# Two stages of attention: the product with the values in two halves, and the finish of a group moved into the next group's turning

## The chip, the core and the metric

The kernel runs on one core of a Trainium2 chip. The metric is the device time of one execution in microseconds (us). All times below are us unless said otherwise. The engines are TensorE (PE; its weight loads are PEld), VectorE (DVE), ScalarE (ACT), GpSimd (POOL) and the DMA queues, of which SyncE (SP) issues nearly all.

## The reference

A token array `x` of 4 x 512 x 128 passes four layers, each on the layer-normed or plain `x` and added back with a gate: cross attention with one head, a quantised feed-forward layer, cross attention with 16 heads of 8 against 154 context tokens, and a mixture of four attention experts. The change touches the last two:

```python
# 16-head cross attention
scores = jnp.einsum('bqhd,bkhd->bhqk', q, k) * scale
weights = jax.nn.softmax(scores, axis=-1)
out = jnp.einsum('bhqk,bkhd->bqhd', weights, v).reshape(B, Lq, D)
return out @ w_o + b_o
# experts: for each e, the tokens whose top-2 experts contain e, of each batch
att = jnp.einsum('bqhd,bkhd->bhqk', q, k) * sm_scale
att = jax.nn.softmax(jnp.where(validg[:, None, None, :], att, -1e9), axis=-1)
y = jnp.einsum('bhqk,bkhd->bqhd', att, v).reshape(b, s, d) @ wo[e] + bo[e]
out = out.at[bidx, order].add(wg[..., None] * y)
```

## The kernel before

The two stages share one scheme. A **group** is one batch in the cross attention (4 groups) and one pair of batch and expert in the mixture (16 groups, run in order of their number of 128-token tiles). The data at hand give five groups of one tile, five of two, two of three and four of four; the program has a loop body and a last body for each number (`group(v, last)`), and chooses at run time.

For a group, TensorE's `attend` goes through **blocks**: 128 keys of four heads. A block has `banks` banks of scores, 4 for three and four tiles, 2 for two, 1 for one; a **turn** of the loop treats two banks. In each turn TensorE computes the transposed scores (`scores`, L838) into one of three PSUM slots of two banks, then two banks of scores of the *next* group in the other orientation (`max_pair`, L789), of which VectorE takes the row maxima (L1577). ScalarE takes the exponential of the scores from PSUM into the buffer `PB` (L1290). The three slots turn round: the scores of turn x+2 wait for the maximum of turn x, the maxima of turn x+1 for the exponential of turn x. When all banks of a block have their exponential, `av` (L852) multiplies by the values `V4` for its four heads, in four matmuls of up to 512 columns in fp32, which end up in four strips of bank 4 or 5; ScalarE copies them out once for four heads (L1279, semaphore `o_free`). With three and four tiles, and in the cross attention, one `av` follows every second turn; with two tiles, every turn.

After the last block comes the **turn-over** of the group, here called its turning: `turn_out` (L886) transposes the output tile by tile into banks 6 and 7, VectorE's `normalise_out` (L1606 to L1611) divides by the sums and frees the bank (`t_free`); `turn_maxima` (L893) transposes the split maxima of the next group, which go through ScalarE (L1272) and a DMA (L406) into the query ring. Then TensorE prepares the group three ahead (`expert_prepare`, L1048 to L1064; `context_prepare`, L926 and L929), **finishes** this group (`finish`: in the experts L938, a matmul with a one-hot matrix `GT` that puts each row back at its token; L942 in the cross attention), waits for ScalarE's copy (`keep_tokens`, L1304), and projects (`project_out`, L950). VectorE adds the result into X (`add_out`, L1619). The finish uses bank 6, the projection bank 7.

GpSimd's order in the experts matters: for group g it waits for the finish of group g-1 (`u_full`), builds the one-hots of g (`one_hot_back`, L642 to L647), waits for all products of g and copies the values of g+1 into `V4` (`values`, L571), and then splits the queries and keys of group g+3 (`split_group`, L539 to L543), which SyncE sends into the rings (`fill`, L400 to L403).

All orders are written out by hand, one program for each engine, tied by counting semaphores.

## Time and profile before

| | us |
|---|---|
| median of three runs | 1190.42 |
| the three runs | 1189.68, 1190.42, 1200.28 |
| the profiled execution | 1200.37 |
| its span in the trace | 1198.7 |
| TensorE matmul busy | 803.0 (67%) |
| VectorE busy | 623.1 (52%) |
| ScalarE busy | 458.3 (38%) |
| GpSimd busy | 186.8 (16%) |
| chain that ended last, by engine | PE 47%, ACT 15%, issue 14%, DVE 11%, DMA 5% |

The table is read from the page of the profile. "Busy" is the time in which an engine executes instructions that the profile counts; "issue" is time in which an engine waited for nothing that the profile shows. The cross attention fills the stretch from about 283 to 441, the experts that from about 520 to 1193.

### The profile page before, as it was taken

The numbers are of one execution on the slowest core, as the hardware profiler recorded it, in microseconds if no ns is written. First come the engines' busy times: TensorE is split into PE (matmuls) and PEld (weight loads), VectorE is DVE, ScalarE is ACT, GpSimd is POOL, SyncE is SP. The second block draws the span as 40 slices with busy tenths as digits, with TensorE's granted clock in tenths as the row PEclk, the third lists the DMA queues.
The fourth block names the chain that finished last, engine by engine and source line by source line (L and its number), as shares of the span: only waits on it lengthen the run. The fifth ranks groups of instructions, "written<-read, shape, count | busy, mean of one in ns | idle before, by whom it ended". The sixth has DMA issues, their size and how long they took to land.

```text
span 1198.7 us, 18243 instructions
## 1 busy us (share of the span) xinstructions
PE 803.0 (67%) x4531; PEld 388.8 (32%) x4567; DVE 623.1 (52%) x1133; ACT 458.3 (38%) x626; POOL 186.8 (16%) x223
## 2 busy tenths in 40 slices
PE   4675604436788743557737888758796878878775
PEld 2453204222333323444424444323323223232212
DVE  6325895353343236554345656547585764757501
ACT  1211751104455432122214444405351644636473
POOL 7000000100100010023222223303212204020200
PEclk9955856557898886556768889869997999999998
DMA  2000000244130100111332333314150502200001
GB/s 76 1 0 1 0 0 1 23 41 44 17 26 2 28 1 10 24 38 26 41 33 34 35 34 39 38 23 43 25 49 8 53 2 33 26 2 0 2 1 37
DMA packets 49509, 27.39 MB, mean 23 GB/s; under 512 B 16757, under 2 KB 49310, under 8 KB 49438
## 3 DMA queue, kind: packets, MB, share of 16 engines
q1 hardware_dynamic: 47989, 26.04, 17.8%
q8 instruction: 44, 0.72, 0.3%
q10 hardware_dynamic: 1449, 0.40, 0.1%
q14 instruction: 27, 0.22, 0.1%
HBM read 5.30 MB, written 1.05 MB: 5 GB/s over the span
## 4 chain that ended last, share of the span: by engine, by line
PE 47%; ACT 15%; issue 14%; DVE 11%; DMA 5%; SPq 4%; DVEq 3%; POOLq 1%; POOL 1%; ACTq 0%
PE bank L852 12%; ACT arena L1290 10%; PE bank L838 8%; PE bank L789 7%; DMA KS<-arena 3%; PE bank L938 3%; PE bank L1048 3%; PE bank L950 2%; PE bank L757 2%; SPq L400 2%; PE bank L886 2%; SPq L401 2%; DVE arena L1577 2%; DVE arena L1387 1%; DMA QS<-arena 1%
## 5 line engine op out<-in xcount | busy, mean ns | idle before, releaser
L1577 DVE TENSOR_REDUCE arena<-bank 128x2 f32<-128x1024 f32 (+4 forms) x290 | 310.2, 1085 | 123.7 <-PE bank L789 118.1
L1290 ACT ACTIVATE arena<-bank 128x1024 f32<-128x1024 f32 (+1 forms) x290 | 280.5, 990 | 200.3 <-PE bank L838 185.3
L789 PE MATMUL bank<-KS,QS 125*128 (+2 forms) x848 | 177.1, 315 | 70.5 <-ACT arena L1290 35.9
L838 PE MATMUL bank<-QS,KS 128*128 (+1 forms) x690 | 171.8, 345 | 21.1 <-DMA QS<-arena 10.1
L852 PE MATMUL bank<-arena 128*9 128x512 f32 (+3 forms) x1440 | 156.0, 512 | 29.9 <-ACT arena L1290 24.4
L789 PEld LDWEIGHTS bank<-KS,QS 125*128 (+1 forms) x848 | 82.3, 103 | 165.8 <-issue 125.4
L838 PEld LDWEIGHTS bank<-QS,KS 128*128 (+1 forms) x720 | 58.9, 99 | 158.4 <-issue 130.2
L886 PE MATMUL bank<-ident,arena 128*128 128x128 f32 x212 | 34.9, 307 | 50.3 <-issue 29.2
L1606 DVE RECIPROCAL arena<-bank 128x16 f32<-128x16 f32 x53 | 13.4, 252 | 106.1 <-PE bank L886 106.1
L539 POOL TENSOR_TENSOR arena<-arena 128x256 f32<-128x256 f32 (+1 forms) x27 | 24.9, 921 | 278.0 <-ACT arena L1256 278.0
L1048 PE MATMUL bank<-arena 128*128 128x128 bf16 (+3 forms) x188 | 44.6, 399 | 32.0 <-issue 32.0
L571 POOL COPY arena<-arena 128x576 f32 (+1 forms) x20 | 13.9, 694 | 322.3 <-PE bank L852 313.1
L1272 ACT COPY arena<-bank 48x512 bf16<-48x512 bf16 x21 | 12.1, 578 | 128.7 <-PE bank L893 128.7
L767 PE MATMUL bank<-arena 128*128 128x128 f32 x96 | 13.4, 311 | 54.8 <-DVE arena L1485 54.8
L852 PEld LDWEIGHTS bank<-arena 128*9 128x9 f32 x1440 | 23.1, 89 | 78.7 <-ACT arena L1290 48.3
L886 PEld LDWEIGHTS bank<-ident,arena 128*128 128x128 f32 x212 | 25.4, 154 | 67.3 <-issue 56.8
L1619 DVE SCALAR_TENSOR_TENSOR X<-bank,gates,X 128x512 f32 (+1 forms) x20 | 14.9, 747 | 61.0 <-PE bank L950 34.9
L938 PE MATMUL bank<-arena 128*128 128x512 f32 x74 | 41.9, 702 | 5.6 <-DVE arena L1611 2.9
L1279 ACT COPY arena<-bank 128x512 f32<-128x512 f32 (+3 forms) x80 | 34.5, 439 | 18.5 <-PE bank L852 18.5
L1261 ACT COPY arena<-bank 128x512 f32<-128x512 f32 (+1 forms) x20 | 9.6, 479 | 83.2 <-PE bank L1048 78.2
L1821 DVE TENSOR_SCALAR arena<-arena 128x512 bf16<-128x512 f16 x64 | 31.6, 553 | 16.2 <-issue 16.2
L1048 PEld LDWEIGHTS bank<-arena 128*128 x192 | 22.8, 121 | 50.5 <-issue 43.0
(250 smaller groups left out, 972.8 us busy)
## 6 DMA issues: line engine op xcount, KB each, us to landing
QS<-arena SPq DMA_DIRECT2D x48, 128.0 KB
KS<-arena SPq DMA_DIRECT2D x24, 128.0 KB
QS<-arena SPq DMA_DIRECT2D x30, 64.0 KB
KS<-arena SPq DMA_DIRECT2D x30, 64.0 KB
QS<-arena SPq DMA_DIRECT2D x12, 96.0 KB
KS<-arena SPq DMA_DIRECT2D x12, 96.0 KB
Wraw<-in_L_ffn_wq_dram SPq DMA_DIRECT2D x17, 64.0 KB, 1.8
Wraw<-in_L_ffn_wk_dram SPq DMA_DIRECT2D x17, 64.0 KB, 1.9
```

The costliest lines, as they stand in the source:

```text
L400: sp.dma_start(QS3[i * HD:(i + 1) * HD, :, bass.ds(slot, n)], qp[:, a, 0:n]).then_inc(fill_loaded, 16)
L539: nc.gpsimd.tensor_tensor(v, v, p[:, 0, :], ALU.subtract)
L789: t = nc.tensor.matmul(ring[max_slot(j)][:, b, jj * (512 // mh):jj * (512 // mh) + n], QS[0:MAXR, bass.ds(at + (h * HS + qt * P), P)], KS[ ...
L838: t = nc.tensor.matmul(ring[score_slot(x)][:, b, jj * N:(jj + 1) * N], KS[:, bass.ds(at + (h * HS + kt * P), P)], QS[:, bass.ds(at + h * H ...
L852: t = nc.tensor.matmul(bank[4 + cp % 2][32 * j:32 * j + VW, 0:N], V4[:, kt, h * VW:(h + 1) * VW], PB[m % 2][:, j * N:(j + 1) * N], start=( ...
L886: t = nc.tensor.transpose(bank[6 + q % 2][:, c * P:(c + 1) * P], Osb[:, c, q * P:(q + 1) * P], ident[:, :])
L938: t = nc.tensor.matmul(bank[6][:, :], ON[:, q, :], GT[:, q, :], start=(q == 0), stop=(q == tq - 1))
L1048: h = nc.tensor.matmul(bank[2][:, 0:n], xr[:, bass.ds(pe.snap(b4 + (r * NT + t)), 1), :].rearrange("p n d -> p (n d)"), G[:, t, 0:n], star ...
L1279: nc.scalar.copy(Osb[:, c, 0:N], bank[4 + c % 2][:, 0:N]).then_inc(o_free, 1)
L1290: nc.scalar.activation(to, ring[score_slot(x)][:, :, 0:hp * N], ACT.Exp).then_inc(s_free, 1)
L1577: nc.vector.tensor_reduce(mrun[:, at:at + 2 * mh].rearrange("p (b j) -> p b j", b=2), ring[max_slot(j)][:, :, :].rearrange("p b (j k) -> p ...
L1821: h = nc.vector.tensor_scalar(G[:, t, :], iota16, posm[:, t, bass.ds(which, 1)], None, ALU.is_equal)
```

## The change

Two things are done together.

**The product in halves.** For groups with four banks to a block (three and four tiles, and the cross attention), `av` is split by columns into two parts. Part 0 goes at the turn at which the whole product stood, part 1 one turn later. Each part has the same four weight loads. The count `av_done` rises after part 1. Groups of one and two tiles keep one part.

**The finish.** A group's finish and projection move from its own turning to that of the next group. The turning of a group now is: finish of tile 0 of the last group, the maxima of the next group, turning of tile 0, finish of tile 1, turning of tile 1, and so on; then the projection of the last group; then the preparation. Finish and projection both use bank 4. Since the last group may have fewer tiles, the program holds one version of `turn_out` for each possible number, and chooses by the register `t_last`. The first group has no finish within its turning, and after the last group of each stage a finish and a projection stand alone. In the cross attention and in the experts, ScalarE's `keep_tokens` and VectorE's `add_out` move along, ahead of their parts of the preparation. GpSimd's and SyncE's programs are not changed. The first use of slot 2 in a group waits for `t_free` in place of `x_added`; the first product waits for `x_added`.

```diff
-                def av(m):
+                parts = 2 if banks == 4 else 1
+
+                def av(step):
+                    m, part = step // parts, step % parts
                     cp, kt = m // tk, m % tk
+                    lo, hi = part * N // parts, (part + 1) * N // parts
                     if m == 0:
-                        pe.wait_ge(v4_full, groups + 1)
+                        pe.wait_ge(v4_full, begun + 1)
+                        wait_count(pe, x_added, n_g, 1)
...
-                        t = nc.tensor.matmul(bank[4 + cp % 2][32 * j:32 * j + VW, 0:N], V4[:, kt, h * VW:(h + 1) * VW],
-                                             PB[m % 2][:, j * N:(j + 1) * N], start=(kt == 0), stop=(kt == tk - 1),
+                        t = nc.tensor.matmul(bank[4 + cp % 2][32 * j:32 * j + VW, lo:hi], V4[:, kt, h * VW:(h + 1) * VW],
+                                             PB[m % 2][:, j * N + lo:j * N + hi], start=(kt == 0 and part == 0), stop=(kt == tk - 1),
                                              skip_group_check=True)
-                    t.then_inc(av_done, 1)
+                    if part == parts - 1:
+                        t.then_inc(av_done, 1)
...
-                    while m < 4 * tk and last_pair(m, banks) < x:
-                        av(m)
-                        m += 1
+                    while step < 4 * tk * parts and last_pair(step // parts, banks) + step % parts < x:
+                        av(step)
+                        step += 1
...
+            def finish(q, tq, expert):
+                if expert:
+                    t = nc.tensor.matmul(bank[4][:, :], ON[:, q, :], GT[:, q, :], start=(q == 0), stop=(q == tq - 1))
+                else:
+                    t = nc.tensor.transpose(bank[4][:, q * P:(q + 1) * P], ON[:, q, :], ident[:, :])
+                if q == tq - 1:
+                    t.then_inc(u_full, 1)
+
+            def finish_ready(tq, expert):
+                pe.wait_ge(o_free, pe.snap(n_c) + 1)
+                pe.wait_ge(t_free, pe.snap(n_t) + 2)
+                wait_count(pe, x_added, n_g, 1)
+                if expert:
+                    pe.reg_add(n_e, n_e, tq)
+                    wait_count(pe, gt_built, n_e)
+
+            def turn_out(tq, last_tq, expert, next_maxima=True):
+                if last_tq:
+                    finish_ready(last_tq, expert)
+                    finish(0, last_tq, expert)
+                if next_maxima:
+                    wait_count(pe, s_free, n_s)
+                    wait_count(pe, m_free, n_m)
+                    turn_maxima()
                 pe.wait_ge(o_free, pe.snap(n_c) + 2)
-                wait_count(pe, u_kept, n_g, 1)
-                wait_count(pe, x_added, n_g, 1)
                 for q in range(tq):
+                    if 0 < q < last_tq:
+                        finish(q, last_tq, expert)
...
             def group(v, last):
...
-                turn_out(v)
-                wait_count(pe, m_free, n_m)
-                turn_maxima()
+                for w in range(v + 1):
+                    with pe.If(pe.snap(t_last) == w):
+                        turn_out(v, w, True)
+                with pe.If(this > 0):
+                    project_last()
                 with pe.If(this < NG - 3):
                     prepare_sized(group_at((this + 3) % NG), tiles((this + 3) % NG), v)
-                finish(this, v, True)
-                project_out(pe.snap(group_at(this) % E), True)
+                pe.reg_mov(t_last, v)
+                pe.reg_mov(e_last, pe.snap(group_at(this) % E))
...
+            for w in range(1, TB + 1):
+                with pe.If(pe.snap(t_last) == w):
+                    finish_all(w, True)
+            project_last()
```

How it moves the instructions of TensorE, in the loop body of a four-tile group. Within `attend`, before (L789 is the maxima, L838 the scores, L852 the product of 9 output rows by 512 columns for four heads):

```order
L789 MATMUL bank<-KS,QS 128x512
L852 MATMUL bank<-arena 9x512 x4
L826 REGISTER_ALU
L838 ISA
L838 MATMUL bank<-QS,KS 128x512
L838 ISA
L838 MATMUL bank<-QS,KS 128x512
L824 REGISTER_ALU
L789 ISA
L789 MATMUL bank<-KS,QS 128x512
L789 ISA
L789 MATMUL bank<-KS,QS 128x512
```

Two turns later the product stands again; between them there is a turn without one. The same place in the changed kernel, where the lines are L790, L839 and L860:

```order
L860 MATMUL bank<-arena 9x256 x4
L827 REGISTER_ALU
L839 ISA
L839 MATMUL bank<-QS,KS 128x512
L839 ISA
L839 MATMUL bank<-QS,KS 128x512
L825 REGISTER_ALU
L790 ISA
L790 MATMUL bank<-KS,QS 128x512
L790 ISA
L790 MATMUL bank<-KS,QS 128x512
L860 MATMUL bank<-arena 9x256 x4
```

Every turn now has a product over 256 columns. The turning of a four-tile group before (L886 turns a tile of the output, L893 the maxima; preparation, finish and projection come behind):

```order
L886 MATMUL bank<-ident,arena 128x128 x4
L883 REGISTER_ALU
L886 MATMUL bank<-ident,arena 128x128 x4
L883 REGISTER_ALU
L886 MATMUL bank<-ident,arena 128x128 x4
L883 REGISTER_ALU
L886 MATMUL bank<-ident,arena 128x128 x4
L369 ISA
L891 REGISTER_ALU
L893 MATMUL bank<-arena 48x128 x4
```

And in the changed kernel, in the version for a last group of four tiles (L890 is the finish of one tile, L928 the maxima, L921 a tile of the output):

```order
L890 MATMUL bank<-arena 128x512
L369 ISA
L926 REGISTER_ALU
L928 MATMUL bank<-arena 48x128 x4
L914 ISA
L918 REGISTER_ALU
L921 MATMUL bank<-ident,arena 128x128 x4
L890 MATMUL bank<-arena 128x512
L918 REGISTER_ALU
L921 MATMUL bank<-ident,arena 128x128 x4
L890 MATMUL bank<-arena 128x512
```

The maxima moved to the front, and the four finishes of the last group stand one ahead of each tile.

## Rows read from the trace of the kernel before

**Rows 1.** Timeline, a four-tile group: start, length, engine, line, operation, [idle before <-releaser].
```profile
1049.78 0.60 PE L838 MATMUL bank<-QS,KS 128*128 x2
...
1050.42 1.97 ACT L1290 ACTIVATE arena<-bank 128x1024 f32<-128x1024 f32 x2 [1.35 <-PE bank L838]
...
1051.58 0.60 PE L789 MATMUL bank<-KS,QS 125*128 x2 [0.33 <-ACT arena L1290]
...
1052.11 1.05 PE L852 MATMUL bank<-arena 128*9 128x512 f32 x8
...
1053.09 0.60 PE L838 MATMUL bank<-QS,KS 128*128 x2
```

**Rows 2.** Timeline of TensorE, a two-tile group.
```profile
705.92 0.61 PE L838 MATMUL bank<-QS,KS 128*128 x4
...
706.90 0.62 PE L852 MATMUL bank<-arena 128*9 128x256 f32 x8
707.45 0.61 PE L838 MATMUL bank<-QS,KS 128*128 x4
```

**Rows 3.** Timeline, second batch of the cross attention.
```profile
340.48 0.64 PE L789 MATMUL bank<-KS,QS 125*128 x4 [0.51 <-ACT arena L1290]
...
341.05 1.05 PE L852 MATMUL bank<-arena 128*9 128x512 f32 x8
...
347.85 1.05 PE L852 MATMUL bank<-arena 128*9 128x512 f32 x8
```

**Rows 4.** Timeline, the last group of four tiles, which has no maxima beside it.
```profile
1161.90 1.05 PE L852 MATMUL bank<-arena 128*9 128x512 f32 x8 [0.68 <-ACT arena L1290]
...
1164.60 1.05 PE L852 MATMUL bank<-arena 128*9 128x512 f32 x8 [0.68 <-ACT arena L1290]
```

**Rows 5.** Timeline of TensorE, a three-tile group.
```profile
822.28 0.83 PE L852 MATMUL bank<-arena 128*9 128x384 f32 x8
...
824.96 0.83 PE L852 MATMUL bank<-arena 128*9 128x384 f32 x8
```

**Rows 6.** Timeline, end of a four-tile group without preparation; first row: a group earlier.
```profile
996.56 3.60 PE L938 MATMUL bank<-arena 128*128 128x512 f32 x8
...
1056.21 0.66 POOL L571 COPY arena<-arena 128x576 f32 x1 [44.45 <-PE bank L852]
...
1057.00 0.23 DVE L1597 TENSOR_TENSOR arena<-arena 128x64 bf16<-128x64 f32 x1
...
1061.59 5.39 PE L938 MATMUL bank<-arena 128*128 128x512 f32 x8 [0.97 <-DVE arena L1611]
...
1067.58 1.56 POOL L644 TENSOR_SCALAR arena<-arena 128x512 f32<-128x512 f16 x1 [0.17 <-issue]
...
1069.12 4.64 POOL L647 TENSOR_SCALAR arena<-arena 128x512 f32<-128x512 f16 x3
...
1069.27 0.38 PE L838 MATMUL bank<-QS,KS 128*128 x1 [0.30 <-issue]
...
1072.46 1.05 PE L852 MATMUL bank<-arena 128*9 128x512 f32 x8
```

**Rows 7.** Timeline, end of a preparation in a two-tile group.
```profile
694.01 1.06 PE L1064 MATMUL bank<-arena 128*128 x4
...
695.40 0.69 DVE L1844 TENSOR_TENSOR arena<-bank,arena 128x512 f32 x1 [1.67 <-PE bank L1064]
...
697.14 1.69 DVE L1821 TENSOR_SCALAR arena<-arena 128x512 bf16<-128x512 f16 x4 [1.05 <-issue]
```

**Rows 8.** Timeline: last product of the first batch, first scores of the second.
```profile
309.58 1.04 PE L852 MATMUL bank<-arena 128*9 128x512 f32 x8 [0.84 <-ACT arena L1290]
...
325.28 0.63 PE L838 MATMUL bank<-QS,KS 128*128 x1 [0.33 <-issue]
```

**Rows 9.** The page's table of DMA queues; the chain of waits (start, length, what).
```profile
q8 instruction: 44, 0.72, 0.3%
...
618.70 13.40 issue
```

More of the change, by code:

```diff
@@ L1374, in _ @@
                 act.nop()
+            keep_tokens()
         @block.vector
@@ L1883, in group @@
                 normalise_out(v, dve.snap((this % 4) * 8 + TB))
-                batch = dve.snap(group_at(this) // E)
+                with dve.If(this > 0):
+                    add_last()
+                dve.reg_mov(b_last, dve.snap(group_at(this) // E))
                 with dve.If(this < NG - 3):
```

82 lines of the change are left out of this document (48 added, 34 removed).

## The prediction

> **What bounds the kernel now.** The chain of waits has TensorE at its head, and the busy table says why that isn't enough: TensorE is two thirds busy, so what counts is the order in which it waits. I read the timeline next, for one steady stretch of each kind of group, then the turns between groups.
>
> In a group of four tiles with the next group's maxima under way, TensorE issues scores (L838), maxima (L789), scores, maxima, product with the values (L852), and again. Scores start at 1049.78, the next even scores at 1053.09: 3.31 us for one block of keys and four heads, which is two turns of the loop [rows 1]. The loop that closes is: exponential from its start to the maxima it lets go, 1.16 (1050.42 to 1051.58); maxima to product 0.53; product to scores 0.98; scores to exponential 0.64. Sum 3.31, the whole period. The odd exponential lies beside it. So the undivided product stands wholly on the path. In groups of two tiles nothing waits: a turn is 1.53 (705.92 to 707.45), of which the product over 256 columns is 0.55 [rows 2].
>
> The cross attention has the same loop at 3.40 (6.80 for two blocks), with 0.57 from maxima to product [rows 3]. Without maxima (the last batch, the last group) a block is 2.70 [rows 4]; with three tiles it is 2.68, the product lasting 0.83 of it [rows 5]. Between groups lie the turns; the two late ones without a preparation are simplest: from the split of the maxima (1057.23) to the first product of the next group (1072.46) is 15.2, of which the finish is 5.39, and ScalarE's copy of it and the projection 2.3 more, until the scores at 1069.27 [rows 6].
>
> **Part one: the product in halves.** Columns stay the same, weight loads double. Two halves of 256 cost 2 x 0.55 = 1.10 on TensorE against 0.98, so it works 0.12 more per block, and one half leaves the closed loop.
> - Four tiles, maxima beside: the loop becomes 1.16 + 0.53 + 0.55 + 0.64 = 2.88 for two turns. TensorE's own work is now that of the two-tile groups, the same columns per turn: 1.53, so 3.06. The larger holds: 3.06, a gain of 0.25 for each of 3 groups x 15 inner blocks, **11.3**. VectorE's maximum (about 1.3 of each turn) would hide.
> - Cross attention: loop 1.16 + 0.57 + 0.55 + 0.64 = 2.92, TensorE at most 3.06. I take 2.97, nearer the loop because its maxima have only 154 keys: 0.43 x 3 x 7, **9.0**.
> - Without maxima: product, odd scores, exponential: 0.55 + 0.64 + 1.16 = 2.35 against 2.70: 0.35 x (7 + 15), **7.7**.
> - Three tiles: half of 384 columns by the same rule (half and 0.06) takes 0.33 off; in one of the two groups VectorE's 512-wide maxima allow less, so 0.25 x 22, **5.5**.
>
> Sum 33.5. Bounds: TensorE may not reach 3.06 (a conflict each turn gives back the 0.12 and more: 20), or the loop alone decides everywhere (2.88: 42).
>
> **Part two: the finish inside the next turning.** Every group now finishes the group before it, and the maxima are turned first.
> - Two late turns without preparation. Between split and finish lay 4.4, of which the maxima and three tiles take about 2.0 when nothing waits; three finishes at 0.9 (3.60 for four, where TensorE had been busy) make 2.7. The full sum stands at about 1061.9, and scores could start at 1064.0 instead of 1069.27. But GpSimd waits for that sum before it builds the next one-hots, and the copy of the values is queued behind them in its order. Before, that copy came at 1056.21, long ahead of the sum [rows 6]. Now it is sum, 0.5, one-hots 6.2 (1067.58 to 1073.76), copy 0.7: 1069.4. The first product, at 1072.46 before, waits for it: gain 2.9 each, **5.9**. This is the wait that takes the place of the one removed.
> - Turns with a preparation (13 of experts). The finish and its copy leave, but they had covered two things: keeping queries, keys and values after the last projection (VectorE's values end at 696.09 against 695.07, so about 1.1, for the group's head waits for the newest count), and VectorE's one-hots, which end 3.8 after that projection (697.14 + 1.69) [rows 7]. The next scores can come 1.1 after it, but their maxima's slots come free only when VectorE is there. Against that, part of the finish (the first product) fits the wait for the last output copy. Net 0.3 for one tile, 0.5 for two, 1 for three, 2 for the one turn of four: 1.5 + 2.5 + 2 + 2 = **8.0**.
> - Cross attention: the first turn has no finish and no projection (15.7 before [rows 8]); about 4.3 goes. The next two gain the waits around the finish, 2.5 each. The stage's end then has two projections one after the other and must wait for the first to be added: it loses 5. Net **4.3**.
> - The end: the last group's finish is bare as before, but its one-hots can be built only after the sum before it, which now falls into the same turn: 6.2 + 0.5 behind that sum. It loses **6.5**.
> - Code. TensorE's program grows by a fifth or so. Each group chooses its turning among up to five variants by the size of the last. Passing over large unexecuted variants is dear when the code is met for the first time: 13.40 after the last one-tile group [rows 9], over some three blocks of code, so 4.5 a block. One more block is crossed after the last three-tile group: **4** lost. In loops already run, a return costs little: 0.30 of issue before the scores at 1069.27 [rows 6]. I charge 0.2 for each of 15 turns, **3** lost. Ends: 0 and 20.
>
> Part two nets 5.9 + 8.0 + 4.3 - 6.5 - 4 - 3 = 4.7. Ends: -15 (the preparation turns lose 1 each and the branches 0.5) and +20 (TensorE keeps its full clock through the turns, as the two finishes of 5.39 and 3.60 for the same work show it can matter).
>
> Together 38. The profiled execution took 1200.4 around its span of 1198.7, so it would take 1162. The median of the runs is 10 lower, 1190.4 (they fall at 1190 and 1200), and I put the forecast against that: **1152**.
>
> A rule against this change. The row of the instruction queue shows 44 packets, 0.72 MB, 16 KB each [rows 9], and the loop return at 0.30 shows no refetch for a body that the program's text puts at about five such packets. The Trainium skill, page "Runtime: NRT & Kernel Launch", section "Instruction fetch mechanics", says that only two 16 KiB pages are held and that a taken branch beyond them forces a fetch. By it each pass through a larger loop would pay, before as after; the trace disagrees for this body. Whether six packets still fit, no row shows.
>
> **The rivals.**
> - *Both as worked out*: 1152, chance 0.50.
> - *The turns give the gain back*: the preparation turns expose ScalarE and VectorE by 1.5 more each, 13 x 1.5 = 20. For it: [rows 7]. Time 1172. Chance 0.17.
> - *A warm TensorE*: turns filled with finishes keep the full clock, so preparations and projections run faster too. Part two then gives 20: 1137. Chance 0.17. For it: the finish of four tiles at 5.39 against 3.60 [rows 6]; against it: the waits for semaphores stay.
> - *Halves don't shorten the loop*, because the half goes where the scores wait anyway: only part two remains, 1186. Chance 0.09. The sum 3.31 with no remainder speaks against it.
> - *Branches decide, slower*: the choice of a turning passes over 37 smaller variants (5 x 1 + 5 x 2 + 2 x 3 + 4 x 4). If each costs a fetch as after the one-tile groups, or if the larger body of the four-tile loop (six packets) no longer stays loaded, the gain of 38 is gone from 1.0 each; at 2.0 each the time is 1152 + 74 = 1226. The return at 0.30 speaks against it. Chance 0.07. By the page's rule named above the fetch would be paid here at every pass.
>
> **How the numbers follow.** A measurement of this kernel tells about 1% from no change, that is 1178.5 and 1202.3. Forecast, give-back and warm TensorE lie below 1178.5: 0.84. The halves that do nothing, and a little of the give-back, lie within: 0.09. Slower: 0.07. The range of 1130 to 1176 holds the give-back at 1172, the warm case with 7 to spare for bounds of part one, and leaves out 0.16 and some tails.
>
> **What would show each step.** In a four-tile group, two scores of equal parity 3.05 apart with no wait of TensorE for ScalarE, and the product in groups of four records at 256 columns; cross attention 2.97; last group 2.35. The late turns: GpSimd's copy of the values as the releaser of the first product, about 12 after the split. The last stretch: a wait of TensorE for GpSimd before the final finish. The instruction queue: about 54 packets if nothing is refetched; many more is the slower rival. The forecast is wrong if TensorE shows waits in each turn of the four-tile groups, if issue time before the turning exceeds 1, or if the granted clock falls in the steady stretches.

## The result, and the profile after

The changed kernel takes 1176.69 us (median of four runs, 1175.57 to 1178.55), the kernel before in the same comparison 1194.24 (1189.68 to 1200.28): ratio **0.9864**, 95% interval 0.9816 to 0.9911, so clear of 1 but less than 2% apart. It is faster by 17.6, where 38 were forecast, and 0.7 outside the range. From the page of the profile after:

```profile
span 1173.8 us, 20463 instructions
...
PE 818.8 (70%) x5482; PEld 394.8 (34%) x5527; DVE 626.9 (53%) x1133; ACT 468.0 (40%) x626; POOL 186.0 (16%) x223
...
q8 instruction: 53, 0.87, 0.3%
...
PE 52%; issue 14%; DVE 11%; ACT 8%; DMA 5%; SPq 4%; DVEq 3%; POOLq 2%; POOL 1%; ACTq 0%
```

ScalarE's share of the chain has gone from 15% to 8%: the exponential's loop no longer closes over the product. Issue is 14% as before. The instruction queue carried 53 packets, against 44 in [rows 9].

Four stretches of TensorE's timeline answer to [rows 1, 3, 4, 5] (start, length, engine, line, operation): four tiles, cross attention, the last group, three tiles.

```profile
926.10 0.60 PE L839 MATMUL bank<-QS,KS 128*128 x2
...
927.07 0.62 PE L860 MATMUL bank<-arena 128*9 128x256 f32 x8
...
929.14 0.61 PE L839 MATMUL bank<-QS,KS 128*128 x2
```
```profile
330.63 0.61 PE L839 MATMUL bank<-QS,KS 128*128 x2
...
333.61 0.60 PE L839 MATMUL bank<-QS,KS 128*128 x2
```
```profile
1130.49 0.60 PE L839 MATMUL bank<-QS,KS 128*128 x2
...
1132.81 0.60 PE L839 MATMUL bank<-QS,KS 128*128 x2
```
```profile
823.54 0.50 PE L839 MATMUL bank<-QS,KS 128*128 x2
...
826.03 0.50 PE L839 MATMUL bank<-QS,KS 128*128 x2
```

A block takes 3.04 (forecast 3.06), 2.98 (2.97), 2.32 (2.35) and, in the first of the two three-tile groups, 2.49 (2.35), with no wait inside. So the steady loops of part one came as worked out or nearly so, and the loss must be in the turnings and at the groups' heads. There stand three things that the kernel before doesn't have. The head of the first four-tile group, on TensorE and VectorE:

```profile
914.05 0.60 PE L839 MATMUL bank<-QS,KS 128*128 x2 [1.76 <-DVE arena L1897]
...
914.36 3.12 DVE L1874 TENSOR_SCALAR arena<-arena 128x512 bf16<-128x512 f16 x4 [1.05 <-issue]
...
917.40 2.34 DVE L1625 TENSOR_REDUCE arena<-bank 128x2 f32<-128x1024 f32 x2
...
918.75 1.03 PE L839 MATMUL bank<-QS,KS 128*128 x2 [2.20 <-DVE arena L1625]
```

The scores begin 0.3 before VectorE's four one-hots of the preparation. The first maximum, which must free a slot, stands behind them; TensorE waits 2.20 and then runs scores at 1.03 instead of 0.60. The middle of the first three-tile attend, TensorE:

```profile
813.94 0.50 PE L860 MATMUL bank<-arena 128*9 128x192 f32 x5
819.36 0.81 PE L860 MATMUL bank<-arena 128*9 128x192 f32 x3 [4.92 <-issue]
820.11 0.82 PE L839 MATMUL bank<-QS,KS 128*128 x2
```

This is straight-line code, in the middle of four-matmul groups, with nothing to wait for: "issue" for 4.92, then the slower forms again (0.82 for 0.50). The only other trace of its cause is one packet of the instruction queue, which starts at 815.5, 3.9 before the stall ends, while the fills keep the 16 DMA engines 52 to 63% busy; that it is a late fetch is my reading. And the end of the span, TensorE and GpSimd:

```profile
1153.57 1.15 PE L971 MATMUL bank<-arena 128*128 x8 [0.35 <-ACT arena L1348]
...
1154.91 4.64 POOL L647 TENSOR_SCALAR arena<-arena 128x512 f32<-128x512 f16 x3
...
1159.60 5.77 PE L890 MATMUL bank<-arena 128*128 128x512 f32 x8 [4.88 <-POOL arena L647]
```

From the last product (1144.85) to the end of the span are 28.9; before, from 1178.09, 20.6.

### The profile page after: what moved, and what is told of

Read it like the earlier page. It is cut to its first block, busy times and chain, and to the rows that moved or that the text cites. A ratio compares the mean times of both kernels' runs of the same rounds, so it can differ in the third digit from the quotient of the medians.

```text
span 1173.8 us, 20463 instructions
## 1 busy us (share of the span) xinstructions
PE 818.8 (70%) x5482; PEld 394.8 (34%) x5527; DVE 626.9 (53%) x1133; ACT 468.0 (40%) x626; POOL 186.0 (16%) x223
## 3 DMA queue, kind: packets, MB, share of 16 engines
q1 hardware_dynamic: 47989, 26.04, 18.1%
## 4 chain that ended last, share of the span: by engine, by line
PE 52%; issue 14%; DVE 11%; ACT 8%; DMA 5%; SPq 4%; DVEq 3%; POOLq 2%; POOL 1%; ACTq 0%
PE bank L839 12%; PE bank L860 11%; PE bank L790 8%; PE bank L890 4%; DMA KS<-arena 3%; ACT arena L1334 3%; DVE arena L1625 2%; PE bank L757 2%; PE bank L1080 2%; PE bank L971 2%; SPq L400 2%; SPq L401 2%; PE bank L921 2%; DVE arena L1435 2%; DMA QS<-arena 1%
## 5 line engine op out<-in xcount | busy, mean ns | idle before, releaser
L1625 DVE TENSOR_REDUCE arena<-bank 128x2 f32<-128x1024 f32 (+4 forms) x290 | 310.2, 1084 | 119.2 <-PE bank L790 117.1
L1334 ACT ACTIVATE arena<-bank 128x1024 f32<-128x1024 f32 (+1 forms) x290 | 285.1, 990 | 174.9 <-PE bank L839 155.1
L839 PE MATMUL bank<-QS,KS 128*128 (+1 forms) x681 | 180.4, 359 | 59.7 <-issue 24.2
L790 PE MATMUL bank<-KS,QS 125*128 (+2 forms) x848 | 183.7, 325 | 41.0 <-ACT arena L1300 22.4
L860 PE MATMUL bank<-arena 128*9 128x256 f32 (+2 forms) x2400 | 183.3, 385 | 18.3 <-ACT arena L1323 5.5
L790 PEld LDWEIGHTS bank<-KS,QS 125*128 (+1 forms) x848 | 84.6, 105 | 124.2 <-issue 90.2
L839 PEld LDWEIGHTS bank<-QS,KS 128*128 (+1 forms) x720 | 52.6, 100 | 177.4 <-issue 169.0
L860 PEld LDWEIGHTS bank<-arena 128*9 128x9 f32 x2400 | 38.8, 90 | 117.8 <-issue 70.0
L890 PE MATMUL bank<-arena 128*128 128x512 f32 x74 | 48.7, 751 | 38.9 <-issue 24.2
L642 POOL COPY arena<-arena 128x4 f32 x16 | 3.0, 191 | 422.9 <-PE bank L890 422.5
L1080 PE MATMUL bank<-arena 128*128 128x128 bf16 (+3 forms) x188 | 34.8, 329 | 27.1 <-issue 26.8
L921 PE MATMUL bank<-ident,arena 128*128 128x128 f32 x212 | 35.5, 299 | 1.0 <-ACT arena L1323 0.5
L647 POOL TENSOR_SCALAR arena<-arena 128x512 f32<-128x512 f16 x21 | 32.6, 1563 | 0.0
```

Of the source, the lines that this page charges most:

```text
L647: nc.gpsimd.tensor_scalar(GT[:, q, :], iota16, tok4[:, q:q + 1], None, ALU.is_equal).then_inc(gt_built, 1)
L790: t = nc.tensor.matmul(ring[max_slot(j)][:, b, jj * (512 // mh):jj * (512 // mh) + n], QS[0:MAXR, bass.ds(at + (h * HS + qt * P), P)], KS[ ...
L839: t = nc.tensor.matmul(ring[score_slot(x)][:, b, jj * N:(jj + 1) * N], KS[:, bass.ds(at + (h * HS + kt * P), P)], QS[:, bass.ds(at + h * H ...
L860: t = nc.tensor.matmul(bank[4 + cp % 2][32 * j:32 * j + VW, lo:hi], V4[:, kt, h * VW:(h + 1) * VW], PB[m % 2][:, j * N + lo:j * N + hi], s ...
L890: t = nc.tensor.matmul(bank[4][:, :], ON[:, q, :], GT[:, q, :], start=(q == 0), stop=(q == tq - 1))
L921: t = nc.tensor.transpose(bank[6 + q % 2][:, c * P:(c + 1) * P], Osb[:, c, q * P:(q + 1) * P], ident[:, :])
```

## The experiments

Each kernel is timed against the kernel before in its own comparison. That kernel's medians there were 1197.94, 1200.27, 1196.88, 1197.26 and 1194.19, so ratios count, not times. The stages below are each from one profiled execution: "cross" runs from the first scores of the first batch to the first scores of the experts, "end" from the start of the last product to the span's end. Attends are measured from their first scores to the start of their last product. How far one profile can be trusted shows in the row of e6 (below), whose kernel does the same work as the one before: its stages differ from those of the kernel before by 7.6 in cross and 4.1 in four tiles, and by 0.7 or less elsewhere.

| | ratio | cross | one tile | two | three | four | end |
|---|---|---|---|---|---|---|---|
| before | 1 | 239.6 | 123.0 | 170.0 | 114.6 | 250.0 | 20.6 |
| before, with blocks that never run (e6) | 0.997 | 247.2 | 122.9 | 169.5 | 115.3 | 245.9 | 20.7 |
| halves alone (e1) | 0.972 | 233.0 | 119.4 | 168.6 | 112.8 | 230.0 | 19.0 |
| moved finish alone (e2) | 1.007 | 236.5 | 118.5 | 168.7 | 119.9 | 247.1 | 29.7 |
| changed kernel | 0.986 | 225.0 | 115.8 | 170.0 | 122.6 | 230.8 | 28.9 |
| one-hots spread (e5) | 0.975 | 225.7 | 119.2 | 169.6 | 109.7 | 226.2 | 30.0 |
| finish moved in cross attention only (e16) | 0.962 | 225.3 | 116.4 | 168.5 | 117.0 | 232.4 | 20.6 |
| its second run (e16b) | 0.964 | 225.4 | 117.7 | 166.5 | 118.0 | 229.1 | 20.4 |

### Each part alone

**e1_halves**: the kernel before, with the edit of `av` only. 

> The kernel before with the halved product alone; finish and turning as they were. Theory A (the loops shorten as forecast, and the turns between groups ate the rest): 20 to 30 us under the kernel before, that is about 1166 to 1174 against 1194; four-tile groups take 48 instead of 52.4 from first scores to last product, batches of the cross attention 26 instead of 28.7. Theory B (the two halves are paid again somewhere outside, by more code to be fetched): under 12 faster, and issue stalls longer than in the kernel before in groups of three and four tiles.

Measured: 1164.18, ratio **0.9718** [0.967, 0.9767], which is 33.8 less. A four-tile turn of it:

```profile
929.63 0.60 PE L838 MATMUL bank<-QS,KS 128*128 x2
...
931.15 0.60 PE L838 MATMUL bank<-QS,KS 128*128 x2
```

1.52 a turn, and 47.5 for each of the three inner four-tile attends instead of 52.4. Theory A had 20 to 30 less; it is more. In the three-tile stage the first attend gained 3.3 (32.4 to 29.1), but the second lost 4.0 (34.0 to 37.9), with a stall in its middle that the kernel before doesn't have:

```profile
876.78 0.51 PE L856 MATMUL bank<-arena 128*9 128x192 f32 x6 [2.25 <-issue]
```

So a stall inside an attend doesn't need the moved finish.

**e2_finish**: the changed kernel, with

```diff
-                parts = 2 if banks == 4 else 1
+                parts = 1
```

> The changed kernel with the product undivided: the moved finish alone. Theory A (turns between groups bring nothing in sum: dearer code fetch, one-hots of VectorE bare, later end): within 6 us of the kernel before, either sign. Theory B (the finish moved brings 10 or more, and the halves are what fell short): 10 to 20 under the kernel before.

Measured: 1203.8, ratio **1.0067** [1.004, 1.0094]: it loses 8, a little more than theory A allowed. The two parts alone multiply to 0.978; together they give 0.986 [0.982, 0.991]. On top of the halves the moved finish costs 17 by the ratios (0.9718 to 0.9864), and 10 by the spans of the two profiles. By stage, against before: cross -3.1, one tile -4.5, two -1.3, three +5.3, four -2.9, end +9.1; sum 2.6 (and 0.6 more ahead of the cross attention). Those of cross and four tiles are no larger than what e6 shows between two profiles of the same work.

### VectorE's one-hots

**e3_onehots_early**: in VectorE's `expert_prepare`, the one-hots of the group four ahead go ahead of the wait for the values.

```diff
+                if then:
+                    then()
                 wait_count(dve, v_full, v_d)
```

> The changed kernel, but VectorE builds the one-hots of the group after next while it waits for the values' projection, ahead of that wait and not behind it. If VectorE's one-hots at the head of each group (3.1 us beside GpSimd in the first four-tile group, maxima waiting for them) cost what the trace shows: 1 to 2 us for each of 12 groups, 12 to 20 us less than the changed kernel, about 1160. If they hide behind other waits (the DMA of the maxima, the issue of the next group): under 4.

Measured: 1179.74, ratio 0.9864 [0.9783, 0.9945]: no gain is seen, in a wide interval. The first three-tile attend went from 40.3 to 36.29 (its wait for the first maximum is gone, its stall stays, 4.38 at 826.84), the first four-tile one from 52.55 to 47.51, but in the two-tile loop the turns grew from 12.5, 13.4 and 14.7 to 15.2, 15.5 and 16.6, since the values are now kept behind the one-hots. The one-tile stage grew by 6.6 too. That moved the delay rather than removed it.

**e5_spread**: one of the four between every third maximum of the next attend.

```diff
+                    if j % 3 == 2 and beside:
+                        beside.pop(0)()
```

> The changed kernel, with VectorE's four one-hots of a group issued one by one between the maxima of the next group (after every third turn) instead of in one block at the head of the attend. In the changed kernel that block stands ahead of the first maximum: 3.12 us at 914.36, and TensorE waits 2.20 us for the first maximum at 918.75, and then runs its first turns cold. Theory A (the block at the head is what makes the three- and four-tile attends with a moved finish 4 to 5 us longer than without one): each of the seven groups from the three-tile stage on gains 2 to 4 us where it has such a wait, 1166 to 1172 in all. Theory B (it only hides a later wait, for the values in GpSimd's queue or for the slots): 1174 to 1180, the waits for a maximum gone and others in their place.

Measured: 1166.83, ratio **0.9748** [0.9685, 0.9811], 14 below the changed kernel by the ratios, the intervals just apart. The same head as above:

```profile
906.43 1.23 DVE L1626 TENSOR_REDUCE arena<-bank 128x2 f32<-128x1024 f32 x1 [1.83 <-PE bank L790]
...
909.32 0.60 PE L839 MATMUL bank<-QS,KS 128*128 x2
...
910.16 0.49 DVE L1884 TENSOR_SCALAR arena<-arena 128x512 bf16<-128x512 f16 x1
```

The first maximum comes 1.08 after the first scores (905.35), not 3.35, a one-hot fits between maxima, and that attend takes 47.52 instead of 52.55. The first three-tile attend takes 28.73 instead of 40.3, and its stall of 4.92 isn't there either. Theory A holds for the wait at the head. With e3 the 11.5 of the three-tile attend come apart: 4.0 went with the one-hots at its head, the other 7.6 with the stall and the low clock behind it. The one-hots also became cheaper, 354 ns each on average instead of 550.

**e19_ctx_spread**: the same spreading where the experts' finish isn't moved (on e16, below). 

> Halves, moved finish in cross attention alone, and VectorE's one-hots spread between the maxima. Theory A (the one-hots stand in the way only where the moved finish pushes them to the group's head): no gain over the same kernel without the spreading, within 3 us of it. Theory B (they cost in any order): 4 to 8 us less.

Measured: 1162.25, ratio 0.9698 [0.9629, 0.9767], against 0.9618 and 0.9635 without: no gain. In the three- and four-tile attends it changes no length by more than 1.4. It is the move that makes this order dear.

### Code

**e4_one_turning**: one version of the turning in each body; each piece of the finish is chosen by `t_last`.

```diff
+            def finish_one(q):
+                with pe.If(pe.snap(t_last) > q + 1):
...
+                with pe.If(pe.snap(t_last) == q + 1):
```

> The changed kernel, but the experts have one version of the turning for each body, in which each finish alone is chosen by the size of the last group; some 1,000 fewer instructions of TensorE. If what it passes over and fetches late is paid (issue stalls of 10.35, 7.08, 6.85, 6.08, 4.92 in the changed kernel, 48 in sum against 37 before): 5 to 15 us less than the changed kernel, with fewer packets in the instruction queue (about 49 against 53). If the branches themselves are what costs, there are more of them here (two for each tile): slower by 2 to 6.

Measured: 1170.77, ratio 0.9793 [0.9738, 0.9847], 50 packets. Some 8 less by the ratios, but the intervals overlap, so it is not shown; in the profile 6.8 are one attend, the first of three tiles, whose stall of 4.92 is gone. A shorter one, of 2.37 at 936.90, stands in the first four-tile attend instead.

**e6_dead_code**: the kernel before, with a block that never runs in each expert body.

```diff
+                with pe.If(this > NG):
+                    for _ in range(128):
+                        nc.tensor.transpose(bank[6][:, 0:P], Osb[:, 0, 0:P], ident[:, :])
```

> The kernel before, with a block of 128 transposes (about 256 instructions of TensorE's stream, 16 KB) that is branched over and never runs, ahead of the turning in each of the 8 expert bodies: 8 blocks of 16 KB. Theory A (code that is passed over is paid as code that is fetched; stalls stand 3.4 us apart for each 16 KB block in the trace before): up to 8 x 3.4 = 27 us more where nothing else hides it, 1210 to 1222, and 8 more instruction packets. Theory B (only code that runs is fetched): 1193 to 1197, 44 packets as before. Two of the eight bodies (the loop bodies of sizes that occur once) may not run at all.

Measured: 1195.88, ratio 0.9969 [0.9943, 0.9996]. From its page:

```profile
q8 instruction: 44, 0.72, 0.3%
```

Not a packet more, for eight blocks of about 256 instructions. Theory B holds: code that is branched over isn't fetched here. So my charge for "passing over" variants was for something that these runs don't show; that it is code run for the first time that costs is then the likelier reading, which e4 and e15 support.

**e17_ctx_pad** and **e18_after_pad**: 64 transposes that never run, half of e6's block, ahead of the last (e17, on e16) or the first (e18, on the changed kernel) three-tile body. 

> The same kernel with 64 transposes (about 128 instructions, half a 16 KB block) that never run, ahead of the last three-tile body, so that what follows lies elsewhere against the blocks in which code is fetched. Theory A (where a block's end falls decides whether its fetch is hidden by a wait or stands in an attend): the stall at 862 moves by half a block, out of that attend or to another place in it, and the time changes by 3 to 8 us with it. Theory B (stalls depend on what the queues carry, not on the code's place): same stall at the same place, same time.

> The changed kernel with 64 transposes that never run (half a block) ahead of the first three-tile body. In the changed kernel that body's attend takes 40.25 us with a stall of 4.92 in its middle at 819.36; the halves alone take 29.05 there. Theory A (the code's place makes the stall): it moves by half a block and the stage is 5 us shorter or the stall shows elsewhere, 1168 to 1177. Theory B (the moved finish makes the wait whatever the place): 1175 to 1180 with the stall where it was.

Measured: 1162.67, ratio 0.9657 [0.9573, 0.9742], and 1180.01, ratio 0.986 [0.9807, 0.9913]; both as without. The stalls, first e17's, then e18's:

```profile
863.12 0.58 PE L790 MATMUL bank<-KS,QS 125*128 x1 [4.17 <-issue]
```
```profile
823.65 0.81 PE L860 MATMUL bank<-arena 128*9 128x192 f32 x3 [4.66 <-issue]
```

The first lies 22.5 behind its attend's first scores, with the same length and at the same kind of instruction as in e16b without the padding (861.67, also 22.5). The second lies 26.8 behind, in the changed kernel 27.9. Counted in matmuls and weight loads, the place is the same to the instruction: the stall ends ahead of the 421st after the first scores in the changed kernel, e3, e7, e18 and e20, and ahead of the 377th in e16, e16b, e17, e8 and e19. Theory A falls: padding ahead of a body does not shift the stall in it. That would fit blocks that are counted from the entry of a body, which no run tests. In each of these the last packet of the instruction queue ahead of it starts 3.5 to 3.9 before the stall's end. In e5 a packet starts 218 instructions behind the first scores of the first three-tile attend and the next 441 behind; in the changed kernel, with the same TensorE program, the first of the two starts only 419 behind. Why it starts so late there is not shown.

### GpSimd

**e7_values_first**: `values` ahead of `one_hot_back`.

```diff
-                one_hot_back(g, tk)
                 with pool.If(g < NG - 1):
                     pool.wait_ge(v_kept, pool.snap(g) + 2)
                     values(pool.snap((g + 1) % 4), pool.snap(tk * 4))
+                one_hot_back(g, tk)
```

> The changed kernel, with GpSimd's copy of the next group's values (V4) ahead of its turning back of the one-hots (GT) instead of behind it. Theory A (the moved finish delays GpSimd's queue, and the first product of a group waits for V4): the 9.9 us that the products wait for V4 go, 1166 to 1171. Theory B (the wait moves on: GT is then later, and the finish, which now stands between the turnings, waits for GT): 1175 to 1182, with a wait for GT ahead of the finish.

Measured: 1174.34, ratio 0.9801 [0.9734, 0.9868]: 7.5 less by the ratios, with intervals that overlap. In the profile three of the four four-tile attends are shorter, by 1.5, 1.1 and 1.9, so there the products had waited for the copied values; the wait of 4.89 for GpSimd at the end is as it was.

**e20_once** (on the changed kernel) and **e21_halves_once** (on e1): the rows of all groups go to the first group's places, for one set of GpSimd's one-hots.

```diff
+                with pool.If(g == 0):
...
+                        nc.gpsimd.tensor_copy(isb1[:, q:q + 1], iota16[:, q:q + 1]).then_inc(gt_built, 1)
```

> The changed kernel with GpSimd building the one-hots that put tokens back (6.2 us a group of four) only for the first group; later groups count a tiny copy in their place, so that all groups are put back to the places of the first. Theory A (the experts' loss is mostly these one-hots, behind the sum and ahead of the finish and of the copy of the values): 5 us at the end, 1 to 3 at each late turn, and VectorE's one-hots back from 3.12 to 1.69 in the late groups: 1160 to 1166, near the halves alone or below. Theory B (the loss is elsewhere: fetch inside attends, VectorE's order): 1170 to 1174, the end's 5 us alone.

> The halves alone with the same taken out. There the one-hots are built while the next attend runs and nothing is seen to wait for them: both theories expect 1160 to 1165, at most 3 us below the halves alone (1164.2). Lower than that would mean that GpSimd's work slows VectorE's in every kernel, and then the changed kernel's gain must be read against this one.

Measured: 1172.43, ratio 0.9792 [0.9747, 0.9836], and 1162.32, ratio 0.973 [0.9671, 0.9789]. The second is the halves alone, as expected. The first is 4 less by the medians and 9 by the ratios, with intervals that overlap, and stays above the second; the first three-tile attend is still 39.9 with a stall of 4.66, the first four-tile one still 52.55, VectorE's one-hots still at a mean of 682 ns from 640 to 1140 (in the changed kernel 683). So GpSimd's one-hots are not what holds those. At the end:

```profile
1162.16 1.15 PE L975 MATMUL bank<-arena 128*128 x8 [0.35 <-ACT arena L1352]
1165.42 5.19 PE L894 MATMUL bank<-arena 128*128 128x512 f32 x8 [2.11 <-issue]
```

The wait of 4.88 is gone and 2.11 of issue, which it had hidden, has taken part of its place. Of 8.3 that the end had lost, 1.8 came back (27.1).

### The ends

**e8_halves_ctx**: halves everywhere; moved finish in the cross attention alone, the third and fourth batch finished in their own turns.

```diff
+                    with pe.If(b == B - 2):
+                        finish_all(TB, False)
+                        project_out(0, False)
```

> The halves in all stages, and the moved finish in cross attention alone, between groups 0, 1, 2 and 3 but not across the end of the stage: the third and the fourth group finish in their own turns, and the experts finish as in the kernel before. Theory A (the moved finish pays between groups of the same shape with nothing behind the turning, and loses at the stage ends and in the expert bodies): halves alone (ratio 0.972) less two or three turns shorter by 3.5 each, 1155 to 1159 against 1194. Theory B (what the turns gain the attends and the stage end give back): 1162 to 1166, as the halves alone.

Measured: 1163.01, ratio 0.9629 [0.9523, 0.9734]. The third turn is 18.1 instead of 9.8, and of the stage end's 95.9 it gets back 6.1. Its cross stage takes 229.5, against 225.3 in e16 below: no gain from sparing the end.

**e16_ctx_only**: as e8, but the moved finish as in the changed kernel to the end of the cross attention, in the experts' part the code of before:

```diff
-                for w in range(v + 1):
-                    with pe.If(pe.snap(t_last) == w):
-                        turn_out(v, w, True)
...
+                turn_out(v, 0, True, False)
...
+                finish_all(v, True)
+                project_out(pe.snap(group_at(this) % E), True)
```

> The halves in all stages, and the moved finish in all of cross attention, the stage end included, with the experts' finish as in the kernel before. Theory A (the stage end gives back 6 us and the third turn gains 8.7): 1158 to 1162, 2 less than the kernel that keeps the third group's finish in its own turn (1163.0). Theory B (the stage end and the third turn balance, and what the moved finish gains in cross attention is lost ahead of the experts): 1163 to 1166, as the halves alone.

Measured: 1151.14, ratio **0.9618** [0.9592, 0.9645], the best kernel of this study. **e16b_ctx_again** is the same kernel once more. 

> Halves in all stages and the moved finish in cross attention alone, once more. It gave a median of 1151 with a profiled execution of 1163, whose last three-tile attend holds a stall of 4.17 us for instructions (at 862.02, in the middle of straight-line code) and TensorE at half its clock for two turns after it. Theory A (the stall is there in some executions and not in others): again 1148 to 1156 with some near 1163, and if the profiled one is short, that attend takes 34 us instead of 39.6. Theory B (the chip of that call was fast): 1159 to 1164.

Measured: 1155.65, ratio **0.9635** [0.9573, 0.9697]. It repeats, but not for the reason of theory A: the stall of 4.17 is in this profile too, and that attend takes 40.3. The profiled executions of both (spans 1161.1 and 1157.1) are each the longest of their runs, so the stage table shows them 3 to 12 longer than their medians, and no record says in which stage.

**e10_end_direct**: the changed kernel, the last two expert groups finished in their own turns.

```diff
+                with pe.If(this > NG - 3):
+                    finish_all(v, True)
+                    project_last()
+                    pe.reg_mov(t_last, 0)
```

> The changed kernel, whose last two expert groups finish in their own turns, as before (the third last group's finish is still moved). In the changed kernel the last product lies 28.95 us ahead of the span's end, in the kernel before 20.6. Theory A (the end loses because the last turning carries two finishes, and the second waits 4.88 us for GpSimd's one-hots behind the first): the end is 8 us shorter again, the turn of the second last group 2 to 4 us longer, 1170 to 1173 in all. Theory B (the turn of the second last group takes back all of it): 1175 to 1178.

Measured: 1185.45, ratio 0.9913 [0.9881, 0.9944]: both theories fall. By the ratios it is 6 slower than the changed kernel, though the intervals still overlap (0.9881 to 0.9911). The second last turn:

```profile
1105.09 1.15 PE L971 MATMUL bank<-arena 128*128 x8 [0.35 <-ACT arena L1348]
1111.13 6.29 PE L890 MATMUL bank<-arena 128*128 128x512 f32 x8 [4.89 <-POOL arena L647]
1118.21 1.15 PE L971 MATMUL bank<-arena 128*128 x8 [0.79 <-ACT arena L1348]
1120.34 1.47 PE L839 MATMUL bank<-QS,KS 128*128 x6 [0.98 <-issue]
```

It is the end of the changed kernel, moved one group up with the same 4.89: wherever two finishes meet in one turn, the second waits for the one-hots behind the first. The turn takes 24.5 instead of 12.56, and the last stretch gets only 4 back, for it now has a stall of 4.85 for instructions in its own finish (L890, at 1167.41). Later passes of the one-tile and two-tile loops also show 2.1 to 2.6 of issue ahead of a group's first scores, where the changed kernel instead waits 1.8 to 2.0 for VectorE.

**e14_spread_end** and **e15_spread_end_small**: e10 with the spreading of e5, and that with the one turning of e4. 

> The changed kernel with VectorE's one-hots spread between the maxima (which gave 1166.83 alone) and the last two expert groups finished in their own turns. If the two causes are separate, their gains add: 1166.8 less 4 to 6, 1160 to 1163, which is no slower than the halves alone (1164.2). If the end's loss is not what the last turning's second finish costs: 1166 to 1168.

> The same, with one version of the turning in each body, in which branches choose each piece of the finish (about 200 fewer instructions on TensorE's stream; alone it gave 6 us). If the code that runs but once is a cost of its own: 1155 to 1160. If its gain came only from where the stalls fell in the attends, which the spreading has already removed: 1160 to 1164, as without it.

Measured: 1173.99, ratio 0.9816 [0.9783, 0.985], and 1167.08, ratio 0.9762 [0.9734, 0.979]. The spreading gives 11 on e10, about what it gave on the changed kernel, so the two add up as separate causes would, but with the other sign than hoped: the direct finish costs 8 here (6 in e10). The one turning gives 6.5 more here, with intervals that hardly overlap: fewer instructions to run are then worth something of their own (50 packets for the changed kernel's 53 in e4, 52 for 55 here), though the branches and the order of the finish's pieces changed with them.

## Why the prediction was wrong

**Part one was right in mechanism, and its sum was partly luck.** Forecast 33.5, measured alone 33.8. Three of the four block times are within 0.03. The shares were less exact: the inner four-tile attends gave 14.5 for 11.3, the three cross attends with maxima 5.2 for 9.0, the two attends without 7.9 for 7.7, the three-tile stage 1.8 for 5.5 (the stall of 2.25 in it). Those are 29.4; of what is left, most is issue ahead of two first turnings (15.97 and 9.46 before, 10.98 and 8.88 in e1), which I had not in the sum. So errors of either sign met near the forecast.

**Part two had the wrong sign**: +4.7 forecast, -3 by the profiles and -8 by the times, alone; with the halves, -10 by the profiles. By stages, the changed kernel against e1: cross 8.0 gained (forecast 4.3), one and two tiles 2.2 (4.0), three tiles 9.8 lost (forecast 2 gained in its turns, and the 4 of the code lost), four tiles 0.8 lost (7.9 gained), end 9.9 lost (6.5). So the three- and four-tile stages miss by 8 and 9, and they are the miss.
- *Late turns, 5.9*: right in mechanism, too large. The rows in the changed kernel, with GpSimd's copy of the values ahead of the first product:

```profile
1044.51 0.60 PE L839 MATMUL bank<-QS,KS 128*128 x2 [1.33 <-issue]
...
1047.99 0.67 POOL L571 COPY arena<-arena 128x576 f32 x1
...
1048.99 0.62 PE L860 MATMUL bank<-arena 128*9 128x256 f32 x8 [1.00 <-ACT arena L1334]
```

  From the end of the maxima's split (1035.50) to that product is 13.5, against 15.2 in [rows 6]: 1.7, not 2.9. The copy starts 12.5 after the split (forecast 12). In the next turn the row names the copy as the releaser:

```profile
1109.27 1.04 PE L860 MATMUL bank<-arena 128*9 128x256 f32 x8 [0.99 <-POOL arena L571]
```

  Against e1 the two late turns are 3.1 and 1.6 shorter, but the attends behind them 1.1 and 2.2 longer, and e7 takes 1.1 and 1.9 of that away again: most of the gain came back as this wait. The whole four-tile stage gave 2.9 in e2.
- *Turns with a preparation, 8.0*: this is the step that failed. I wrote that VectorE's one-hots end 3.8 after the last projection and that "their maxima's slots come free only when VectorE is there", and then still put a gain of 0.3 to 2 on each of these turns. It costs 2.36 and 2.20 of waiting at the heads of the first three-tile and the first four-tile attend, and TensorE at half its speed behind them: 3.3 and 4.1 of these two attends in e2, where they hold no stall. With the halves a stall comes to the first of them; e5 gets 11.5 and 5.0 back in the two. In the one- and two-tile stages the move gave 5.8 in e2 (forecast 4.0); with the halves these stages are 3.6 shorter and 1.4 longer than in e1. The three-tile stage lost 5.3 (e2) to 9.8 (changed kernel against e1), where I had 2 gained in its turns and 4 lost in code.
- *Cross attention, 4.3*: e2 gave 3.1; its stage end lost 7.0 (forecast 5), its three turns gained 11.2 (forecast 9.3) and its attends lost 1.2. With the halves it is worth 8.0, from 233.0 to 225.0: the turns gain 8.1, the stage end loses 5.6, and the four attends are 5.6 shorter than in e1. That last part was not in the sum, and it goes with TensorE's granted clock (the number ahead of the last two in each row), here the last attend in e1 and in the changed kernel:

```profile
401.69:425.01 23.32, 20.97 (x161) 4.09 (x160) 0.75 (x1) 18.27 (x20) 0.00 (x0) 0.81 0.07 15
```
```profile
389.64:410.76 21.12, 18.25 (x158) 4.13 (x159) 0.65 (x1) 18.27 (x20) 0.00 (x0) 0.93 0.05 9
```

  Over the four attends it is 0.83, 0.84, 0.84 and 0.81 in e1, and 0.83, 0.88, 0.87 and 0.93 in the changed kernel; over the three turns between them 0.74, 0.92 and 0.92, and 1.00, 1.00 and 0.96. With half speed and full speed as the two levels, TensorE spends 36 of e1's four attends at the lower and 26 of the changed kernel's; an estimate from these is that the difference is worth about 5. So the rival of a warm TensorE came true in this stage. In the experts it did not: in the first three-tile, the first and the last four-tile attend the granted clock is 0.88, 0.94 and 0.92, against 1.00 in e1. Why it holds in the one stage no run tests.
- *The end, -6.5*: mechanism right (4.88 of waiting for GpSimd), size -9.1 in e2, -9.9 for the changed kernel against e1. Even without that wait most of it stays (e20), in issue and in the second finish's own chain. It weighs most once the one-hots are spread: with e5's order, the experts up to the last product take 624.6 against 631.3 in e16b, which would be 6.7 gained by the moved finish, and the end takes 9.6 back. The 6.7 are not shown, though: e5's profiled execution is 3.4 below its median and e16b's 3.3 above.
- *Code, -4 and -3*: the sum of 7 is near what e4 got back (about 8, or 6.5 in e15), which is luck, for the reason was wrong. Code that is passed over costs nothing (e6). Code that runs the first time seems to cost where a block arrives late, and that can be in the middle of an attend (4.92). No attend of before, e2 or e6 has such a stall, with 44, 49 and 44 packets; e1 has one.

**The base.** I put the forecast against 1190.42, the median of three runs. In the comparisons its medians were 1194 to 1200. The forecast ratio, 0.968, gives 1156 from 1194 and 1159 from 1197; the base is some 4 to 7 of the 25 that I was off.

**The rivals.** That the turns give the gain back (1172) came nearest. I had priced it as exposing ScalarE and VectorE by 1.5 at each of 13 turns; in fact it was concentrated, in two heads, a stall and the end. The slower case didn't come: 53 packets, where about 54 were foretold if nothing is fetched twice. Six of them, of 16 KB each, start in the first pass through the four-tile loop (914 to 985), and none from 978.2 to 1114, while the second and third pass run: the body stays loaded. By the Trainium skill, page "Runtime: NRT & Kernel Launch", section "Instruction fetch mechanics", only two blocks of 16 KiB are held and a taken branch out of them forces a fetch; the packet count disagrees for these loops. The same section begins by giving TensorE 128 KiB, which is eight such blocks, and with that these packets agree; the prediction left this out. The same section has the cost of crossing a block "mostly hidden"; if the 4.92 in the middle of an attend is a late block, it is a case in which it isn't.

**What stays open**: why the stall at 819.36 vanishes when the one-hots are spread, though TensorE's program is the same and as many packets are fetched; what sets the granted clock in the cross attention; why e16's times lie between 1149 and 1163, wider than a stage's effect; and the 6 or so of the end's loss that neither GpSimd's one-hots nor a direct finish gives back. A second buffer for those one-hots, which would let them be built ahead, was not tried.

## What to carry to other kernels

Halving the operation that closes a loop gave the block times that the loop's sum said, since the profile had each of its terms; work moved between groups had no such sum, and the terms "hidden" and "net" were guesses. Before an operation is moved off the critical path, look at what it had been covering: here the finish gave VectorE time for its one-hots and GpSimd time for its own, and each showed up as a wait at the next group's head or at the end. And test the parts of a combined change apart: here one part carried more than the whole gain, and the second paid clearly only in the cross attention, where two of its three turns have no preparation behind them.

## What the runs showed of the hardware

- About 256 instructions a body that are branched over cost nothing that can be seen and are not fetched: 44 packets with and without them, ratio 0.9969 [0.9943, 0.9996].
- A loop body that took six packets of the instruction queue on its first pass took none on the next two (changed kernel, 978.2 to 1114).
- A stall of 2.3 to 4.9 for instructions can stand in straight-line code. In the changed kernel other transfers keep the DMA engines 52 to 63% busy in it, and TensorE runs at half speed behind it: by microseconds the granted clock is 1.00 to 819, 0.53, 0.50, 0.50, 0.76, and 1.00 again from 823. In e16b, e18 and e20 it stays at 0.50 for six microseconds or more.
- Such a stall sits at the same instruction (376 matmuls and weight loads behind the first scores in e16b and e17, 420 in the changed kernel and e18) when 64 transposes that never run are put ahead of the body.
- Four one-hots that VectorE builds in one block at a head took 3.12; spread between its maxima they took 354 ns each on average.
